# Attention gathers of a graph network: clearing a spare column behind three of seventeen gathers in place of sixteen

**Profile.** The page is one execution under the profiler, slowest core; times in us unless marked ns, Lnnn a source line. Parts: engine busy times, 40 slices in busy tenths (PEclk is TensorE's granted clock), DMA queues, the critical chain, the costliest instruction groups (busy, mean ns, idle before and its releaser), DMA issues. The chain is left out here.

```text
span 4705.3 us, 70756 instructions
## 1 busy us (share of the span) xinstructions
PE 3784.4 (80%) x15901; PEld 2484.0 (53%) x15902; DVE 2246.1 (48%) x8098; ACT 1463.7 (31%) x2768; POOL 2511.3 (53%) x3955
## 2 busy tenths in 40 slices
PE   3897646666666666797699999979989999879999
PEld 1222324444444444686477777634444444467777
DVE  6997757777777777436211112133333333222322
ACT  3995222222222222126344444310111111133333
POOL 6400037777777777103443444357777777556555
PEclk9999977777777777895699999989999999989999
DMA  4443223333333333006666666568787887656665
GB/s 134 173 177 117 58 72 97 99 99 97 98 100 97 98 98 98 27 0 173 186 204 180 201 182 185 150 204 248 240 246 240 246 246 238 184 174 202 204 200 176
DMA packets 346842, 734.83 MB, mean 156 GB/s; under 512 B 77407, under 2 KB 171229, under 8 KB 341985
## 3 DMA queue, kind: packets, MB, share of 16 engines
q0 software_dynamic: 176144, 461.72, 34.3%
q10 hardware_dynamic: 100178, 157.63, 10.5%
q1 hardware_dynamic: 70268, 113.00, 7.1%
HBM read 622.28 MB, written 109.84 MB: 156 GB/s over the span
## 5 line engine op out<-in xcount | busy, mean ns | idle before, releaser
L856 POOL DMA_INDIRECT a_gathered<-table,record x850 | 808.2, 951 | 824.6 <-issue 502.9
L2201 POOL DMA_INDIRECT l_gathered<-table,record x782 | 754.7, 965 | 323.7 <-issue 281.3
L2390 PE MATMUL bank<-l_gathered,l_onehot 128*125 128x512 f32 x1564 | 717.2, 610 | 98.7 <-DMA l_gathered<-table,record 81.0
L1784 POOL DMA_INDIRECT l_gathered<-table,record x578 | 546.3, 945 | 460.8 <-POOL stats L1788 209.5
L1205 PE MATMUL bank<-a_gathered,a_onehot 128*125 128x264 f32 x1700 | 594.4, 511 | 166.4 <-DVE a_gathered L1009 166.4
L1898 ACT ACTIVATE l_part<-l_packed 128x1000 fp32r<-128x1000 bf16 (+1 forms) x396 | 414.0, 1071 | 567.8 <-PE bank L1973 348.3
L2390 PEld LDWEIGHTS bank<-l_gathered,l_onehot 128*125 128x125 f32 x1564 | 292.9, 192 | 499.9 <-issue 346.8
L1205 PEld LDWEIGHTS bank<-a_gathered,a_onehot 128*125 128x125 f32 x1700 | 408.4, 252 | 269.4 <-DVE a_gathered L1009 96.0
L1973 PE MATMUL bank<-rows_first,l_part 125*125 125x512 f32 x1650 | 406.6, 406 | 29.1 <-ACT l_part L1898 29.1
L1973 PE MATMUL bank<-rows_last,l_part 125*125 125x512 f32 x1650 | 395.1, 399 | 10.4 <-ACT l_part L1898 10.4
L1973 PEld LDWEIGHTS bank<-rows_first,l_part 125*125 125x125 f32 x1650 | 309.4, 188 | 120.0 <-issue 43.9
(11 more groups left out here) (280 smaller groups left out, 5368.5 us busy)
## 6 DMA issues: line engine op xcount, KB each, us to landing
l_packed<-adjacency ACTq DMA_DIRECT2D x265, 250.0 KB, 4.2
adjacency<-d_stage SPq DMA_DIRECT2D x35, 1562.5 KB
l_packed<-adjacency ACTq DMA_DIRECT2D x132, 281.2 KB, 3.5
l_gathered<-table,record POOLq DMA_INDIRECT x1360, 4.6
a_gathered<-table,record POOLq DMA_INDIRECT x850, 2.8
table<-rows_first POOLq DMA_DIRECT2D x50, 250.0 KB, 3.4
table<-l_work ACTq DMA_DIRECT2D x50, 250.0 KB
l_source_rows<-table ACTq DMA_DIRECT2D x50, 250.0 KB
```

The costliest lines, as they stand in the source:

```text
L856: pool.indirect_dma_start(out=gathered0[s][:, j * TW:(j + 1) * TW], out_offset=None, in_=table0, in_offset=bass.IndirectOffsetOnAxis(ap=re ...
L1784: pool.indirect_dma_start(out=gathered[g][:, j, :], out_offset=None, in_=table, in_offset=bass.IndirectOffsetOnAxis(ap=record[k.t][:, j, 0 ...
L2201: pool.indirect_dma_start(out=gathered[:, j * w:(j + 1) * w], out_offset=None, in_=table, in_offset=bass.IndirectOffsetOnAxis(ap=record[t] ...
L2390: last = pe.matmul(total[0:NB, 0:w], onehot[t][:, j, :], rows[:, j, :], start=False, stop=(j == T - 1), skip_group_check=True)
```

**Starting point.**

| what | value |
|---|---|
| median of 3 runs | 4707.72 us |
| profiled execution, its own time | 4707.12 us |
| its span | 4705.3 us |
| busy over the span: PE, DVE, ACT, POOL | 80%, 48%, 31%, 53% |
| gathers of the attention, L856 | 850, 808.2 us busy, 951 ns each |
| idle of POOL before them | 824.6 us, of it 308.4 us (784 times) behind the clear in L861 |
| from issue to landing of such a gather, median | 2.8 us |

**Task.**

```python
h = jnp.maximum(_layernorm(x), 0.0)
Qh, Kh, Vh = ...                         # projections, 8 heads of 32
s = jnp.einsum('nhc,nhc->nh', Qh, Kh) / jnp.sqrt(32.0)
alpha = leaky_relu(s[src] + s[dst], 0.2) # with a loop from each node to itself
m = segment_max(alpha, dst)
e = jnp.exp(alpha - m[dst])
a = e / segment_sum(e, dst)[dst]
attn = segment_sum(Vh[src] * a[:, :, None], dst).reshape(N, 256)
x = x + batch_norm(h + attn @ Wo + bo) ... # then a feed-forward part
# the second layer, three sums over neighbours with products behind them, is left as it is
```

**Change tried.** The clear of the column and the wait for it are taken out of the loop over single gathers. They stand once behind the last gather of each of the first three quarters, around the wait for the next quarter of the buffer, which was there before too. So a round has three clears in place of sixteen. The fetch of the next edge range (`beside`) stays behind the fifth gather. Everything else is the same, the later layers too.

```diff
@@ gather(s, beside) of GpSimd, in the attention
                                 in_offset=bass.IndirectOffsetOnAxis(ap=record[s][:, j, 0:1], axis=0),
                             ).then_inc(rows_gathered[s], 16)
-                            if j < T - 1:
-                                pool.memset(pause[:, :], 0.0).then_inc(pause_done, 1)
-                            if j == j1 - 1 and q < NQ - 1:
-                                wait_apart(pool, quarters_used[s], before * NQ + q + 2, 1)
                             if j == QUARTERS[0][1] and beside is not None:
                                 found = beside()
-                            if j < T - 1:
-                                pool.wait_ge(pause_done, j + 1)
+                        if q < NQ - 1:
+                            pool.memset(pause[:, :], 0.0).then_inc(pause_done, 1)
+                            wait_apart(pool, quarters_used[s], before * NQ + q + 2, 1)
+                            pool.wait_ge(pause_done, q + 1)
                     pool.sem_clear(pause_done)
```

**After the run.** The edit saved 1.4% of the run time.

The changed kernel takes 4640.08 us, the median of 6 runs (4633.57 to 4644.51); the kernel before takes 4707.48 us in the 6 runs that were compared with it. The ratio is 0.9859, with a 95% interval from 0.9846 to 0.9871: 67 us less.

The account below looks back on a forecast made before the run. The prediction took GpSimd's stream of gathers to bound the attention: 12 or 13 clears at 0.08 us, about 1.0 us a block, 48 to 52 us over 50 blocks. 4707.7 less 50 gives 4658 us, range 4638 to 4700 us (8 in 10).

Parts of the forecast that it names:

- gathers set the pace: In the attention GpSimd's stream of gathers sets the pace; VectorE waits for each block's last gather, 3.5 us each.
- a clear costs 0.08 us: Between attention gathers: 1.33 us start to start with a clear, 1.25 us without, so 0.08 us, not 0.38 us, each.
- fetching the edge range may save nothing: At one of a block's 13 places the edge-range fetch ran beside the clear, so 12 or 13 places save 0.08 us.
- the sum, 48 to 52 us: Attention: 12 or 13 clears times 0.08 us, about 1.0 us a block, 48 to 52 us over 50 blocks.
- gathers without a gap between them and a busy VectorE hinder each other: Attention: 0.15 us more per gather makes a block 1.5 us longer, some 4785 us; slower by over 0.2%: 0.19.
- VectorE's wait covered the change: In the attention VectorE's slack of 3.5 us per block exceeds the 1.0 us saved, so all of it counts.

**Why the prediction was right, and 17 us short.**

**The main cause.** The attention's pace is set by GpSimd, which issues 17 gathers a block one after another, and the change takes 13 waits a block out of that chain. With a clear and a wait for it behind each gather, gathers start 1.33 us apart; without, 1.25 us. With all sixteen clears left in but waited for only at the ends of the quarters and of the round, gathers again start 1.25 us apart, and the kernel takes 4655.3 us (0.9891 of the time before). So it is the wait that costs, not the clear. The stretch from the attention's first gather to its last shrinks from 1260.1 to 1194.0 us, which is all that the profiled executions differ by (65.9 us). Of these 66.1 us, 45.9 come from eleven plain places, 13.3 from the place behind the 11th gather, 7.8 from the end of the round and 2.0 from the fetch of the edge range; the ends of the quarters gave 3.1 back.

**That gathers set the pace: right.** VectorE waited for the last gather in each of the 50 blocks, 198.6 us in all; after the change it waits 129.3 us, 69.3 us less. The saving came out of that wait nearly one for one.

**That a clear costs 0.08 us and not the 0.38 us that its rows show: right.** The 0.11 us of the clear and the 0.27 us of idle time behind it were set against the 0.30 us that the wide layer's gathers, which have no clear, leave between them anyhow. The difference is 0.08 us. Eleven plain places of the thirteen saved 45.9 us over 50 rounds, 0.083 us each. To count 0.38 us for each would have given 247 us (13 times 50 times 0.38).

The Trainium skill, "Perfetto Trace Analysis", section "DMA Instruction — SWDGE (GPSIMD)", says that such an instruction is pushed into a wait queue, and that the sequencer is then ready for the next one, before the DSPs begin on it. The trace agrees: in the changed kernel the sequencer runs the branch that closes a round while the 14th of its 17 gathers is under way, and with no clear in the round even the gathers behind a wait on a register's value mostly follow after 0.30 us.

**That fetching the edge range may save nothing at its place: nearly so.** It saved 2.0 us there, and not the 4 us (50 times 0.08) of another place.

**What was mis-sized: the sum, 48 to 52 us, was 17 us short, by two terms.** The measured 4640.1 us is only 2 us inside the range's low end of 4638 us. The first term is a gap that the prediction did not look for. Before, 2.85 us lay between the 11th and the 12th gather in every sixth block, 8 times; with 1.33 us as the usual distance that is 12 us. In the kernel before with the clear and the wait behind the eleventh gather alone taken out, these gaps are gone, the attention is 11.7 us shorter and the kernel 0.9974 of its time; in the changed kernel with the clears behind the 9th, 10th and 11th gather put back, all 8 are back in the same blocks, and it takes 4660.9 us. So it takes the wait at that place for them to show. They do not come from the length of the copy that is never run: with the clears thinned only in that copy, the time stayed (ratio 0.9999) and so did the gaps, and with that copy left as it was, the gain was there in full (0.9863 against 0.9859).

Of the packets that load instructions in the kernel before, one starts about 6 us ahead of the 11th gather in every second block, with a long gap or without, so they don't single these passes out.

The second is the end of the round, 7.8 us. There the sequencer compares the edge range for a branch and sets up the next round's waits. Before, it runs that branch behind the start of the 16th gather, 1.59 us (median) ahead of the next round's first gather; in the changed kernel, with no clear to wait for there, behind the start of the 14th, 4.37 us ahead, in 49 of 50 rounds each. So this work now goes on beside the last gathers. With the wait for the last clears put at the round's end, the branch comes 1.65 us ahead and the place takes 78.9 us in place of 67.7. The rows of one branch, before (the 16th gather starts at 922.9 us) and after (the 14th at 905.4 us):

```profile
L874 POOLq COMPARE_BRANCH  x1: 53/53/53, 924.2 to 924.2; - x1
...
L872 POOLq COMPARE_BRANCH  x1: 53/53/53, 906.1 to 906.1; - x1
```

Against these two stand 3.1 us that the ends of the quarters lost. GpSimd, now faster, waits more often there for a quarter that TensorE has to free: 36.6 us over 54 times in the attention, 13.4 us over 18 times before. That this is what the 3.1 us are wasn't tested.

**The rival, that gathers without a gap between them and a busy VectorE hinder each other: did not happen to any size.** A gather takes 955 ns in place of 951, 4 us over all 850, and VectorE's busy time is 2246.4 us against 2246.1.

**What the kept clears cost.** A clear and a wait for it around a wait on a register's value are the dear ones: 1.86 us from gather to gather at an end of a quarter. The sequencer stands at the clear's wait until 1.09 us behind the gather's start, and 0.73 us pass from there to the next gather. With no clear at all the distance fell to 1.25 or 1.26 us in the median, and the kernel to 4580.3 us (0.9725). About 116 us were gained in the quarter ends and in the fetch of the edge range, and 54 us were given back at the round's end, where GpSimd then waited for TensorE to free the first quarter, and TensorE for VectorE's weighing.

**What to carry to other kernels.**

Price an instruction in a serial chain by the distance from start to start with and without it, from a stretch of the same trace where it is missing; its own busy time and the idle time behind it overstate it when something must pass there anyhow (here 0.38 us shown, 0.08 us real). Add up such distances by their place in the loop over all rounds, since medians hide rare long gaps, and look at the sequencer's rows at a place that is out of line. And when the engine that sets the pace gets faster, ask beforehand whose release it will meet next: here VectorE's wait covered the change, but a larger one ran into TensorE's freeing of the buffer.

**What the runs showed of the hardware that was not expected.**

- A clear of one column between two gathers is free when it isn't waited for: 0.11 us of clear and 0.19 us behind it fill the 0.30 us that lie between gathers in any case. Waited for, 0.27 us lie behind it.
- A clear and a wait for it around a wait on a register's value cost 0.6 us on GpSimd (1.86 against 1.25 us from gather to gather), seven times what they cost between plain gathers. It isn't the register instruction, which in the changed kernel had already run: the sequencer's own wait ended 0.73 us ahead of the next gather.
- GpSimd's sequencer ran ahead of its engine, by three gathers at the end of a round (4.37 us), until an instruction that waits for GpSimd's own clear held it (1.59 us). There the wait's price is the register work that it kept from starting early.
- In every third pass of the loop the sequencer came 1.5 us late, in some kernels 2.5 us, to the same register instruction, in the same eight blocks of each kernel whose round has a clear; with no clear at all the instruction's place varies too much to tell. Where it had to wait for a clear at that place, 1.4 to 1.6 us more showed between two gathers, elsewhere 0.3 us at most.
